# The expert results of five batches are added up on POOL instead of VectorE

### What is the reference?

```python
shared = gelu(x @ W1s + b1s) @ W2s + b2s
topw, topi = top_k(softmax(x @ Wr), 2)
topw = topw / sum(topw)
mask = sum(one_hot(topi, E) * topw[..., None], axis=-2)
h = gelu(einsum('bsd,edf->bsef', x, W1p) + b1p)
priv = einsum('bsef,efd->bsed', h, W2p) + b2p
routed = einsum('bsed,bse->bsd', priv, mask)
return x_before_norm + shared + routed          # x is (16, 512, 128) float32
```

### Which lines change?

POOL takes batches 0, 1, 2, 3 and 6: for each of a batch's two expert results, one product of 128x512 with the weights (broadcast along the features) in place, and one sum of 128x512 into `x2_all`, each waiting on the one before. VectorE keeps the other eleven batches in its form, spread over the twelve periods. The gathers come in another order (4, 0, 5, 1, 7, 2, 8, 3, 9, 6, 10 to 15), and the stores wait on the counter of the engine that adds up their batch.

```diff
+ON_POOL = (0, 1, 2, 3, 6)
...
+        on_dve = [b for b in range(NB) if b not in ON_POOL]
+        early = on_dve[0:len(ON_POOL)]
+        arrivals = [b for two in zip(early, ON_POOL) for b in two] + on_dve[len(ON_POOL):]
+
         def adds(i):
             periods = NB - EARLY
-            return [n for n in range(NB) if round(n * (periods - 1) / (NB - 1)) == i]
+            return [b for n, b in enumerate(on_dve) if round(n * (periods - 1) / (len(on_dve) - 1)) == i]
+
+        def added(b):
+            return 4 * (ON_POOL.index(b) + 1) if b in ON_POOL else 2 * T * (on_dve.index(b) + 1)
 
         def final_in(i):
-            def whole(i):
-                added = [b for n in range(i + 1) for b in adds(n)]
-                return 0 if i < 0 else min(EARLY + i + 1, len(added))
-            return range(whole(i - 1), whole(i))
+            done = [max(b - EARLY, [n for n in range(NB - EARLY) if b in adds(n)][0]) for b in on_dve]
+            late = [2 * (n + 1) for n in range(len(ON_POOL))]
+            return [b for b, n in zip(on_dve, done) if n == i] + [b for b, n in zip(ON_POOL, late) if n == i]
...
             def y_in(b):
                 r = b % RING
                 if b >= RING:
-                    sp.wait_ge(sh_add, 2 * T * (b - RING + 1))
+                    sp.wait_ge(pool_add if b - RING in ON_POOL else sh_add, added(b - RING))
...
             def out_to(b):
                 sp.wait_ge(sh_comb, b + 1)
-                sp.wait_ge(sh_add, 2 * T * (b + 1))
+                sp.wait_ge(pool_add if b in ON_POOL else sh_add, added(b))
...
+            for b in ON_POOL:
+                r, m = b % RING, added(b) - 4
+                pool.wait_ge(gathered[r], 16)
+                pool.wait_ge(sh_comb, b + 1)
+                a = x2_all[:, b].rearrange("p (t d) -> p t d", d=D)
+                for k in range(2):
+                    y = yg[:, r, :, 1 - k]
+                    pool.tensor_tensor(y, y, keep[:, b, k * T:(k + 1) * T].unsqueeze(2).to_broadcast([P, T, D]), ALU.mult).then_inc(pool_add, 1)
+                    pool.wait_ge(pool_add, m + 2 * k + 1)
+                    pool.tensor_tensor(a, a, y, ALU.add).then_inc(pool_add, 1)
+                    pool.wait_ge(pool_add, m + 2 * k + 2)
...
-                if last or b < sum(len(adds(n)) for n in range(i)):
-                    dve.wait_ge(sh_add, 2 * T * (b + 1))
+                if last or [n for n in range(i) if b in adds(n)]:
+                    dve.wait_ge(sh_add, added(b))
```

More of the change, by code:

```diff
@@ L191, in build @@
         xcb_in, out_saved, gathered = [sem(f"xcb_in{r}") for r in range(XCB)], sem("out_saved"), [sem(f"gathered{r}") for r in range(RING)]
-        sh_up, sh_h, sh_split, sh_down, sh_comb, sh_add = (
-            sem("sh_up"), sem("sh_h"), sem("sh_split"), sem("sh_down"), sem("sh_comb"), sem("sh_add"))
+        sh_up, sh_h, sh_split, sh_down, sh_comb, sh_add, pool_add = (
+            sem("sh_up"), sem("sh_h"), sem("sh_split"), sem("sh_down"), sem("sh_comb"), sem("sh_add"), sem("pool_add"))
         TABLES = 13
@@ L366, in _ @@
                     xc_in(EARLY + i + XCB)
-                for b in (2 * i, 2 * i + 1):
-                    if b < NB:
-                        y_in(b)
+                for b in arrivals[2 * i:2 * i + 2]:
+                    y_in(b)
                 for b in final_in(i - 1):
@@ L995, in add_up @@
                     if k == 1:
-                        dve.wait_ge(sh_add, 2 * T * b + T)
+                        dve.wait_ge(sh_add, added(b) - T)
                     for t in range(T):
```

### What does the profiler show before the change?

One profiled execution on the slowest core, in us unless ns is written; L12 is line 12 of the kernel. 1 busy time (PEld: TensorE's weight loads), 2 busy tenths in 40 slices (PEclk: granted clock), 3 DMA queues, 4 the chain that ended last, 5 costly groups with the idle time before them and its releaser, 6 DMA issues.

```text
span 595.8 us, 17903 instructions
## 1 busy us (share of the span) xinstructions
PE 500.6 (84%) x4818; PEld 391.6 (66%) x4819; DVE 502.1 (84%) x1539; ACT 396.9 (67%) x938; POOL 340.0 (57%) x338
## 2 busy tenths in 40 slices
PE   1778889888888887466789999999999999888883
PEld 1556656566655655325578888888888888556662
DVE  1588888898888988868379999999999999579997
ACT  2777666777777665466366666666667676677771
POOL 5222777787878887767026666666666677700000
PEclk9998889999999999767999999999999999999998
DMA  8474666555555554623323233233323222089922
GB/s 263 156 222 148 186 185 180 181 195 181 181 181 199 195 181 137 185 94 112 98 70 89 84 89 88 84 89 87 85 84 89 89 74 68 12 295 271 291 63 72
DMA packets 86228, 83.87 MB, mean 141 GB/s; under 512 B 8412, under 2 KB 66418, under 8 KB 86194
## 3 DMA queue, kind: packets, MB, share of 16 engines
q1 hardware_dynamic: 77266, 65.78, 36.5%
q0 software_dynamic: 8928, 17.67, 8.9%
HBM read 52.73 MB, written 27.41 MB: 135 GB/s over the span
## 4 chain that ended last, share of the span: by engine, by line
PE 44%; DVE 18%; issue 12%; POOL 11%; ACT 8%; DMA 3%; SPq 1%; ACTq 1%; DVEq 0%; POOLq 0%
PE ps L1285 9%; POOL expert_rows L436 7%; PE ps L1269 6%; PE ps L1288 5%; PE ps L1271 5%; PE ps L1270 5%; PE ps L1121 5%; DVE x_all L999 3%; PE ps L1258 2%; DVE h_lo L885 2%; ACT h_hi L540 2%; DVE work L653 2%; ACT adj_sb L539 1%; DVE work L643 1%; POOL expert_out L457 1%
## 5 line engine op out<-in xcount | busy, mean ns | idle before, releaser
L457 POOL DMA_INDIRECT expert_out<-y_sb,dest x142 | 149.1, 1050 | 89.3 <-issue 60.3
L436 POOL DMA_INDIRECT expert_rows<-xr,idx x128 | 137.9, 1077 | 53.7 <-issue 35.4
L604 ACT ACTIVATE adj_sb<-ps,b 128x256 f32<-128x256 f32 x284 | 111.2, 474 | 65.4 <-PE ps L1271 59.2
L1285 PE MATMUL ps<-w,h_hi 128*128 x568 | 97.4, 273 | 1.9 <-DVE h_lo L1021 1.2
L1021 DVE TENSOR_TENSOR h_lo<-adj_sb,h_hi 128x1024 f16<-128x1024 f32 x71 | 87.5, 1233 | 2.4
L1269 PE MATMUL ps<-xb,w 128*128 128x256 f16 x284 | 77.7, 274 | 3.5 <-issue 1.1
L1288 PE MATMUL ps<-w,h_lo 128*128 x568 | 78.0, 219 | 0.0
L1270 PE MATMUL ps<-xb,w 128*128 128x256 f16 x284 | 77.4, 273 | 0.0
L1271 PE MATMUL ps<-xb,w 128*128 128x256 f16 x284 | 77.4, 273 | 0.0
L1148 PE MATMUL ps<-work 128*128 128x128 f32 x512 | 63.3, 283 | 1.7 <-issue 1.4
L1148 PEld LDWEIGHTS ps<-work 128*128 128x128 f32 x512 | 60.3, 196 | 2.8 <-issue 2.6
(11 more groups left out here) (165 smaller groups left out, 1174.6 us busy)
## 6 DMA issues: line engine op xcount, KB each, us to landing
adj_sb<-in_adj_dram SPq DMA_DIRECT2D x16, 1024.0 KB
rows_sb<-expert_rows SPq DMA_DIRECT2D x71, 130.0 KB
work<-in_x_dram SPq DMA_DIRECT2D x32, 256.0 KB
work<-expert_out SPq DMA_DIRECT2D x16, 512.0 KB, 5.0
x_all<-work SPq DMA_DIRECT2D x16, 256.0 KB, 3.5
xn_t<-xc SPq DMA_DIRECT2D x16, 256.0 KB
xcb<-xn_t SPq DMA_DIRECT2D x16, 256.0 KB, 3.3
out_dram<-x_all SPq DMA_DIRECT2D x16, 256.0 KB, 2.2
```

The costliest lines, as they stand in the source:

```text
L436: pool.indirect_dma_start(rows, bass.IndirectOffsetOnAxis(ap=idx[:, p, j:j + 1], axis=0), xr[:, p, j % T].bitcast(I32), None).then_inc(sca ...
L457: pool.indirect_dma_start(ytok, bass.IndirectOffsetOnAxis(ap=dest[:, 2 * k + h:2 * k + h + 1], axis=0), y_sb[:, k % SAVES, h], None, bound ...
L604: last = act.activation(h_sb[:, q, c, 0:BLK], ps[:, 2 * q + c // 2, (c % 2) * BLK:(c % 2 + 1) * BLK], ACT.Gelu, bias=b1[:, bass.ds(e * FC ...
L1285: pe.matmul(ps[:, 4 + q, 2 * s * D:2 * (s + 1) * D], h_hi[:, q, c, s * P:(s + 1) * P], w, start=(c == 0 and s == 0), stop=False)
```

### What were the times without the change?

| | before |
|---|---|
| time, median of three runs | 598.32 us |
| profiled execution, its own time | 597.87 us |
| its span in the trace | 595.8 us |
| busy: PE / DVE / ACT / POOL | 84% / 84% / 67% / 57% |
| last stage, from the first combine to the end of the last | 522.98 to 593.15 us |

### What did the forecast say?

VectorE was taken to bound the last stage: 11.1 us of additions removed, less 2 us of waits, gives a gain of 9 us; with a small loss to POOL, 590 us, range 586 to 606 us.

### Faster or slower?

The kernel now needs 1.6% more time.

The changed kernel took 608.67 us (median of four runs, 607.13 to 612.27) against 598.76 us for the kernel before on the same chip: a ratio of 1.0165, 95% interval 1.0134 to 1.0197. It is slower by about 10 us, where 590 us were forecast.

The account below looks back on a forecast made before the run.

Parts of the forecast that it names:

- the price of POOL beside VectorE: Last stage: what POOL's new work costs VectorE running beside it; forecast as only a small loss on the undisturbed case.
- small loss: Last stage: allowance for POOL disturbing VectorE, added to the undisturbed case to reach 590 us; no separate size given.
- a POOL instruction doesn't stop VectorE as such: From an earlier profile row: beside a POOL instruction of 1.67 us, a VectorE operation with two SBUF inputs took its usual 0.69 us.
- The undisturbed case: Last stage: POOL's new work does not slow VectorE, so the kernel gains 9 us; chance of over 0.5% faster 0.54.
- VectorE sets the pace of the last stage: Last stage: with one expert addition per period, combines start 5.63 us apart, only 0.51 us idle; with two, no idle time.
- A gain of 9 us if POOL disturbs nothing: Last stage: five additions of 2.2 us leave VectorE, 11.1 us, less 2 us for periods where it waits.
- 2 us of new waits: Last stage: without a second addition, periods fall only to 5.2 to 5.6 us, where ScalarE and TensorE let VectorE wait.
- POOL's operations take 1.2 us, perhaps 2: POOL's 20 operations of 128x512, scaled by size from a 128x128 cast of 0.289 us: 24 to 40 us in all.
- POOL keeps up: POOL's 24 to 40 us of work fit the about 55 us from the first gathered batch to the end.
- The strongest way to the other side: POOL's streaming reads hold up VectorE's two-input subtractions and additions: about 19 us against 11 gained, 606 us; chance of slower 0.30.

### Why was the prediction wrong?

The prediction was 590 us, with a range of 586 to 606 us; measured were 608.67 us. The main cause of the loss: while POOL reads SBUF with its products and sums of 128x512, each VectorE addition, which has both inputs in SBUF, waits for a POOL operation. Three groups of eight additions grew from 2.3 to 9.14, 7.38 and 7.33 us, 16.9 us in all. With POOL's operations cut to 128x4 elements the kernel took 592.24 us; with POOL only writing, 590.58 us; with POOL's work whole but VectorE's additions reading their second input from PSUM, 595.16 us.

- The step that failed is the price of POOL beside VectorE. The forecast of 590 us takes 9 us of gain off 598.3 us and puts back a "small loss" of under 1 us for POOL's new work; the runs show 18.8 us in its place, the difference between a last stage of 80.9 us and one of 62.1 us with POOL's operations cut to 128x4 elements. The prediction reasoned that "a POOL instruction doesn't stop VectorE as such", from a POOL instruction of 1.67 us on 128x8 elements, beside which a VectorE operation with two inputs in SBUF kept its 0.69 us. The row was read rightly, with the remark that it reads only eight elements, and then given too much weight. POOL instructions on 128x4 elements left the additions alone in the changed schedule as well (2.35 us for a group that had four of them beside it). Such rows tell of an instruction that hardly reads; they say nothing of one that streams 128x512 from SBUF for all of its time. The undisturbed case was made the likeliest on that row, with a chance of 0.54 for faster.
- That VectorE sets the pace of the last stage: right. With its additions stretched by 16.9 us the stage grew by 10.7 us, although five batches had been taken off it. The period of 5.63 us with 0.51 us idle, from which the prediction reads this, is only one of two kinds: in the kernel before, three of the six periods with one addition after the stage's first are 5.0 us long, with no idle time at all (538.48 to 543.50, for one).
- A gain of 9 us if POOL disturbs nothing, from 11.1 us of VectorE's work less 2 us of new waits: nearly right. With POOL's operations cut to 128x4 elements the last stage took 62.1 instead of 70.2 us, a gain of 8.1 us; VectorE's idle time rose from 4.8 to 6.85 us, as much as the 2 us taken off, and the rest is small gaps.
- That POOL's operations take 1.2 us, perhaps 2, and that POOL keeps up: right. Its products took 1.04 and its sums 1.27 us where nothing held them up, and it was done at 564.4 us, over 43 us before the end.
- The strongest way to the other side, in which POOL's reads hold up VectorE operation for operation, 606 us in all, was the right mechanism, with a chance of 0.30 for slower. Its cost of "about 19" us lies near the 18.8 measured, in part by luck: the additions lost 16.9 us, not 19; the subtractions, which it counted among what is held up, kept their 2.28 us, and POOL waited for three of them instead; and the other 1.9 us are further waits that it didn't have. Its total was too low because it set the whole 11 us against that cost and not the 9 us that the prediction itself expects back. With 9, 598.3 + 19 - 9 = 608 us, beyond the range, which ended at 606.
- The prediction had no term for what follows from the stall: TensorE idle for 6.54 and 4.61 us, a granted clock of 0.66 and 0.58 after it, and a wait of VectorE of 4.92 instead of 2.25 us. It is the smaller part: that wait grew by 2.7 us, VectorE's other waits were 0.8 us shorter, and 1.9 us are left.

The Trainium skill, "SBUF — State Buffer", section "Who interferes with whom", says that a VectorE instruction with two SBUF inputs contends with a GpSimd instruction that reads SBUF and not with one that only writes it, and that with at most one SBUF input, outside the 2-port performance modes, it doesn't contend. All three parts agree with the runs: groups of 7.3 to 9.1 us beside reads, 2.30 us beside fills, 2.27 us with the second input in PSUM.

### What carries over to other kernels?

Before work moves from VectorE to POOL, count the VectorE operations that run beside it with both inputs in SBUF: each can be stretched to the full length of a POOL operation, and short ones suffer most: additions that take some 0.28 us each in an undisturbed group took 1.08 to 1.43 us here. A calm row taken from a POOL instruction of a few elements is no licence for one that streams hundreds per partition; ask whether the sample reads as the new work will. When the same operation's mean duration grows between two traces with no edit to it (346 to 538 ns here), look for another engine busy at that moment, as a stall of this kind is shown as busy time.

### What did the runs show of the hardware?

- The turns go operation by operation. In the group of 9.14 us, the seven POOL operations from 536.13 to 544.78 us keep their 1.04 and 1.27 us with 0.08 us between them, and seven of VectorE's eight additions are stretched to the length of one, 1.08 to 1.43 us. POOL loses nothing to the short additions; it loses 2.1 to 2.2 us where it meets a subtraction of 2.28 us (3.17 and 3.23 instead of 1.04 us for the product).
- Where one operation is well under way, the other engine pays: in the kernel with VectorE's additions reading PSUM, subtractions that started 0.3 to 0.65 us into a POOL operation took 2.67 to 2.90 us instead of 2.29, and a product that started 0.4 us into a subtraction took 2.81 instead of 1.04 us. In the changed kernel the starts lie within 0.05 us of each other; there POOL waited for each of the three subtractions, while seven of the eight additions of a group waited for POOL. What decides so close a meeting is not shown.
- The size of a POOL operation sets what its turn costs VectorE: POOL operations of 128x4 elements, 0.20 us each, waited for subtractions themselves (up to 2.35 us) but left a group of additions with four of them beside it at 2.35 us.
- VectorE's combine, whose other input lies in PSUM, kept its 0.68 us in the changed kernel, beside POOL's work (at 535.07 us, for one) as without it.
- A POOL sum of 128x512 float32 took 1.27 us, and a product with the broadcast weight 1.04 us; a fill of the same size took 0.53 us.
